# Keys of chunk 2 ahead of the scores of chunk 1, and a new order of VectorE's and ScalarE's work in step 1

## What was changed

TensorE computes the first tile of the keys of chunk 2 before the scores of chunk 1 and no longer behind them. VectorE's second step has a new order: `x1_low(2)` stands ahead of `w_low(WO, 1)`; `spread_first(1)` stands behind both `attn_low(0, ...)`; the two residuals and sums of the output of chunk 0 stand ahead of `q_bias(2)`, `k_bias(2)` and the rest; and `norm_stats(0, x_norm, 3)` and `k_bias(2)` stand behind `x2_low(0)`. On ScalarE `q_pads(2)` (padded queries) moves from the front of the second step to behind `x2_high(0)`, ahead of `x1_apply(3)`.

```diff
@@ -672,6 +672,8 @@
             def tensor_step(i):
                 if final(i - 1):
                     return last_tensor_step(i)
+                if first(i - 1):
+                    k_layer(2, "q", (0,))
                 score(i)
                 if final(i):
                     o_layer(i - 1, "v", i, (0,))
@@ -687,7 +689,6 @@
                     attend(0)
                     return
                 if first(i - 1):
-                    k_layer(2, "q", (0,))
                     turn_x1(2)
                     k_layer(2, "q", (1,))
                     q_layer(2, "v", 1)
@@ -907,11 +908,11 @@
                 attn_high(0, 1)
 
             def second_step():
-                q_pads(2)
                 x2_apply(0, 0)
                 attn_copy(1, (0,))
                 x2_apply(0, 1)
                 x2_high(0)
+                q_pads(2)
                 x1_apply(3)
                 ctx_high(3)
                 attn_copy(1, (1, 2, 3))
@@ -1224,26 +1225,26 @@
             def second_step():
                 scores_turn(1)
                 softmax_a(1)
+                x1_low(2)
                 w_low(WO, 1)
-                x1_low(2)
                 softmax_b(1)
                 k_turn(2, 0)
                 k_turn(2, 1)
-                spread_first(1)
                 attn_low(0, 0)
                 attn_low(0, 1)
+                spread_first(1)
                 q_turn(2, 0)
                 q_turn(2, 1)
-                q_bias(2)
-                k_bias(2)
                 o_residual(0, 0)
                 second_stats(0, 0)
                 o_residual(0, 1)
                 second_stats(0, 1)
-                norm_stats(0, x_norm, 3)
+                q_bias(2)
                 w_low(WF, 0)
                 w_low(WF, 1)
                 x2_low(0)
+                norm_stats(0, x_norm, 3)
+                k_bias(2)
                 v_bias(2, 0)
                 v_bias(2, 1)
                 f_residual(0, 0)
```

## The program it belongs to

```python
def reference(x, ctx, g_xattn, g_ffn, Wq, bq, Wk, bk, Wv, bv, Wo, bo, weight, scale, bias):
    # x, ctx: (4, 512, 512) float32; H, HD = 16, 32
    n = layernorm(x)
    Q = (n @ Wq.T + bq).reshape(4, 512, 16, 32)
    K = (ctx @ Wk.T + bk).reshape(4, 512, 16, 32)
    V = (ctx @ Wv.T + bv).reshape(4, 512, 16, 32)
    score = einsum('bshd,bsgd->bshg', Q, K)
    attn = einsum('bshg,bsgd->bshd', softmax(score), V).reshape(4, 512, 512)
    x = x + tanh(g_xattn) * (attn @ Wo.T + bo)
    return x + tanh(g_ffn) * (layernorm(x) @ (weight * scale[:, None]).T + bias)
```

## Baseline

| what | value |
|---|---|
| median time of 3 runs | 274.09 us (273.2 to 275.32) |
| the profiled execution's own time | 274.57 us |
| span of the profiled execution | 272.9 us |
| TensorE busy | 261.9 us (96%) |
| VectorE busy | 218.2 us (80%) |
| ScalarE busy | 154.3 us (57%) |
| GpSimd busy | 103.1 us (38%) |
| chain that ended last: TensorE, VectorE, ScalarE, issue | 49%, 23%, 9%, 9% |

### One profiled run, no edit

How to read it: one execution, slowest core, us unless ns; L and a number is a source line. 1 busy time by engine, 2 the same in 40 slices (tenths; PEclk the granted TensorE clock), 3 DMA queues, 4 the chain that set the end, 5 groups by cost and what they waited for, 6 DMA issues and landing times.

```text
span 272.9 us, 7912 instructions
## 1 busy us (share of the span) xinstructions
PE 261.9 (96%) x3124; PEld 214.1 (78%) x3124; DVE 218.2 (80%) x360; ACT 154.3 (57%) x351; POOL 103.1 (38%) x113
## 2 busy tenths in 40 slices
PE   7999898899999999999999999999999999979994
PEld 7778686788888888887788878887788888857874
DVE  3696999699929995699938997499956998799973
ACT  5465968663892639525691448816395257448310
POOL 3028631420590257301663217512473015413640
PEclk9999999999999999999999999999999999999999
DMA  6999790530476246350492434650444501241313
GB/s 226 377 281 341 157 239 5 135 101 0 156 241 192 35 156 208 140 115 7 167 287 81 73 130 142 228 106 9 154 139 135 115 17 62 79 79 43 113 41 116
DMA packets 57831, 37.04 MB, mean 136 GB/s; under 512 B 35920, under 2 KB 45392, under 8 KB 57808
## 3 DMA queue, kind: packets, MB, share of 16 engines
q1 hardware_dynamic: 57808, 36.73, 45.8%
HBM read 25.71 MB, written 11.01 MB: 135 GB/s over the span
## 4 chain that ended last, share of the span: by engine, by line
PE 49%; DVE 23%; ACT 9%; issue 9%; DMA 5%; POOL 2%; SPq 1%; DVEq 1%; ACTq 0%; POOLq 0%
PE acc L486 37%; ACT late L833 6%; PE attn_ps L486 4%; PE score_ps L621 3%; PE attn_ps L650 3%; DVE stats L988 3%; DMA raw_spare<-wo_t 3%; DMA late<-wv_t 2%; DVE spread L1136 2%; DVE turned L1089 2%; PE score_ps L524 1%; DVE xa_parts L969 1%; DVE late L1173 1%; DVE k_t L1049 1%; DVE x_parts L969 1%
## 5 line engine op out<-in xcount | busy, mean ns | idle before, releaser
L486 PE MATMUL acc<-wf_parts,x_parts 128*128 128x512 f32 (+1 forms) x204 | 46.0, 379 | 0.2 <-DVE late L1165 0.2
L1338 POOL TENSOR_TENSOR rstd<-var_eps,minus_half 128x2 f32<-128x2 f32 (+1 forms) x19 | 15.2, 799 | 78.7 <-DVE var_eps L999 78.7
L833 ACT ACTIVATE late<-attn_ps 32x256 f32<-32x256 f32 x108 | 40.6, 376 | 3.2 <-PE attn_ps L650 0.6
L486 PEld LDWEIGHTS acc<-wf_parts,x_parts 128*128 128x128 f32 x204 | 36.3, 188 | 7.7 <-ACT x_parts L731 1.0
L486 PE MATMUL acc<-wv_parts,ctx_parts 128*128 128x512 f32 x144 | 34.9, 395 | 0.0
L486 PE MATMUL acc<-wk_parts,ctx_parts 128*128 128x512 f32 x144 | 34.7, 395 | 0.0
L805 ACT ACTIVATE k_keys<-k_t,bk_keys 128x64 f32<-128x64 f32 x112 | 27.6, 341 | 12.3 <-DVE k_t L1049 12.0
L486 PEld LDWEIGHTS acc<-wk_parts,ctx_parts 128*128 128x128 f32 x144 | 26.5, 188 | 5.9
L486 PEld LDWEIGHTS acc<-wv_parts,ctx_parts 128*128 128x128 f32 x144 | 26.4, 188 | 5.4
L486 PE MATMUL acc<-wq_parts,x_parts 128*128 128x512 f32 x120 | 28.6, 393 | 0.0
L486 PE MATMUL attn_ps<-wo_parts,xa_parts 128*128 128x512 f32 x120 | 28.0, 389 | 0.0
(11 more groups left out here) (123 smaller groups left out, 466.8 us busy)
## 6 DMA issues: line engine op xcount, KB each, us to landing
x_norm<-x SPq DMA_DIRECT2D x8, 512.0 KB, 5.1
v_scratch<-v_or_norm SPq DMA_DIRECT2D x8, 512.0 KB, 3.5
v_keys<-v_scratch SPq DMA_DIRECT2D x16, 256.0 KB, 3.6
x_res<-x SPq DMA_DIRECT2D x8, 512.0 KB, 3.7
ctx_raw<-ctx_t SPq DMA_DIRECT2D x7, 512.0 KB, 4.9
out<-late SPq DMA_DIRECT2D x13, 256.0 KB, 2.0
x_scratch<-raw_spare SPq DMA_DIRECT2D x5, 512.0 KB, 3.0
raw_spare<-x_scratch SPq DMA_DIRECT2D x20, 128.0 KB, 2.7
```

Source lines behind the costliest of these rows:

```text
L486: last = pe.matmul(dst, left(a, k), right(b, k), start=(n == 0), stop=(n == len(terms) - 1))
L833: nc.scalar.activation(attn_rows(g, q), attn_block(g, q), ACT.Identity).then_inc(a_out, 1)
L1338: nc.gpsimd.tensor_tensor(rstd[which][:, t], var_eps[which][:, t], minus_half[:, t], ALU.pow).then_inc(n_rstd[which], count)
```

## Expected

The prediction took the chain of waits through ScalarE's and VectorE's in-order lists, from 75.5 to about 164 us, to set the pace. TensorE's 1.85 us gain is lost again, plus 2.4 to 2.9: 274.1 + 2.5 = 276.6 us, range 274.0 to 278.0.

## Timing with the edit

Slower: a run takes 1.4% more time than it did.

| kernel | median | runs | ratio to before, 95% interval |
|---|---|---|---|
| before | 273.23 us (271.77 to 278.33) | 14 | |
| after | 277.12 us (276.04 to 279.35) | 14 | 1.0144, 1.0118 to 1.0170 |

What follows compares the result with a forecast made beforehand.

Steps and rivals of the forecast that it cites:

- TensorE's stall would go, and be worth nothing: TensorE, scores(1): the 1.85 us issue stall goes with key matmuls ahead; TensorE gains about 1.85 us, then loses it again.
- 0.7 to 1.2 had been forecast: TensorE, scores(1): the scores themselves end some 0.7 to 1.2 us later, behind 3.04 us of key matmuls.
- x1_apply(3) would move 2.8 to 3.4 us, to 76.5 to 77.1: ScalarE, step 1: x1_apply(3), at 73.72 before, comes 2.8 to 3.4 us later, its sums now standing behind x2_low(0).
- the end of x2_low(0): VectorE, step 1: x2_low(0) ends at about 72.7 instead of 74.75, with TensorE up to 2 us earlier.
- The padded queries would hide under the wait for the sums: ScalarE, step 1: the moved padded queries, 2.19 us, hide under the wait ahead of x1_apply(3).
- x1_low(3) at about 97, TensorE waiting there, the loop giving nothing back: Start of step 2: x1_low(3) goes from 93.99 to about 97; TensorE loses 1.85 us and 2.4 to 2.9 more, never regained.
- The sum, +2.5 us: Whole kernel: 2.5 us added to 274.1 us, giving a forecast of 276.6 us.
- half a microsecond, as TensorE's slack at x1_low(3): TensorE, queries(3): about half a microsecond of slack before x1_low(3) is needed, 1.9 us after queries(3) start.
- the chances: Whole kernel: 0.07 faster by over 1%, 0.50 within 1%, 0.43 slower by over 1%.

## Afterwards

### Why the prediction was right, and where its sizes were off

The kernel became 3.9 us slower (277.12 us against 273.23, ratio 1.0144). The main cause is the place of VectorE's sums for the first layernorm of chunk 3 (`norm_stats(0, x_norm, 3)`), now behind `x2_low(0)`, the low parts of chunk 0's second layernorm. ScalarE's `x1_apply(3)`, which needs these sums, came 3.84 us later, and with it all that follows it on ScalarE and VectorE. Put back alone, with all else of the change kept, the sums brought the kernel to 274.02 us, not measurably different from before (ratio 1.0015, 0.9977 to 1.0053); moved alone in the kernel before, they took it to 278.17 us (ratio 1.0163, 1.0080 to 1.0246).

**TensorE's stall would go, and be worth nothing: right.** The 1.85 us without work inside scores(1) are gone, and the scores ended 0.67 us later, counted from the start of attention(0), TensorE's last work before step 1; 0.7 to 1.2 had been forecast. With the key tile's move alone the kernel took 273.82 us, no measurable change: TensorE waited 0.83 and 1.10 us further on, and ScalarE's x1_apply(3) came 0.28 us later, not earlier.

**x1_apply(3) would move 2.8 to 3.4 us, to 76.5 to 77.1: the mechanism right, the size too small.** It moved 3.84 us, from 73.72 to 77.56. The mis-sized term is the end of x2_low(0), put at about 72.7 by TensorE's gain alone; it was 73.45. Left out was what took the sums' place on VectorE. Beside the query bias and the low parts of weights, GpSimd's root and shift for the second tile of x2(0) took 1.46 and 1.70 us (0.56 and 0.27 in before, and again with the sums put back). So x2_apply(0) of that tile started only 0.43 us earlier than in before (70.57 against 71.00), TensorE idled 1.55 us for it, and TensorE's lead of about 2 us was mostly used up there. The Trainium skill, page "SBUF — State Buffer", section "Who interferes with whom", says that a VectorE instruction with two inputs in SBUF contends with a GpSimd instruction that reads SBUF, and that one with at most one such input, outside the two-port modes, does not. The traces agree: beside the sums, with one input, the root took 0.56 us; beside the bias or the low parts, with two, 1.46. How much of the 3.84 us is due to this was not measured by itself. By estimate it is at most 1.58 us, the 1.41 and 0.17 us that VectorE idled ahead of the two tiles of x2_low(0). It is not the loss by itself: with the sums put back x2_low(0) ended no earlier (29.20 us after the start of attention(0), against 29.09 with the whole change), and the loss was gone.

**The padded queries would hide under the wait for the sums: right.** ScalarE was done with them at 74.80 and then idled 2.75 us until x1_apply(3). Put back to the front of ScalarE's list, they made it slower still, 279.89 us.

**x1_low(3) at about 97, TensorE waiting there, the loop giving nothing back: right.** These low parts of chunk 3, which VectorE makes for TensorE's queries(3), came at 97.43, and TensorE, then half a microsecond ahead of before, waited 3.43 us for it. From there the shift is rigid: VectorE turned the scores at 87.52 and 119.43 us, a step of 31.91 us, against 84.07 and 115.99 in before, a step of 31.92 us; the last scores on TensorE started at 237.56 against 234.09.

**The sum, +2.5 us: too small by 1.4 us.** First, x1_low(3) came 3.44 us later, where about 3.0 had been forecast. Second, the prediction took off half a microsecond, as TensorE's slack at x1_low(3). That failed: counted from the start of attention(0), VectorE's turn of the scores shifted by 3.70 us, and the whole of it reached the end (3.65 us, worked out as 276.3 - 44.36 less 272.9 - 44.61). TensorE's slack at this one wait was no slack of the chain itself: in before the chain of waits ran on over VectorE, GpSimd and ScalarE, and not over TensorE, up to about 164 us. The slack was soon used up. Queries(3), cut in two by the wait, took 5.92 us instead of 5.60, and the transposes that wait for ScalarE's second-layernorm output of chunk 1 took 1.36 us instead of 1.15, so that the values of chunk 3 began at 104.59 instead of 101.15, the full 3.44 us later. Third, the two profiled spans differ by 3.4 us and the medians by 3.9; no trace shows where this last half microsecond arises. That the time of 276.6 us lay only 0.5 us below the measured 277.12 was partly luck: the median of before was 274.09 us when it was made and is 273.23 over all 14 runs. And the chances leaned to the wrong side of 1%: 0.50 stood on a change within 1%, and it was 1.4%.

### What to carry to other kernels

When a short piece of work is moved back in an engine's in-order list, ask which piece now stands ahead of it and what that one waits for. Sums whose input had long been loaded (its load was issued at 52.60 us, the sums started at 73.37) were put behind low parts that wait for work of GpSimd, ScalarE and TensorE, and everything that needed the sums moved with them. A stall removed from an engine that is 96% busy gains nothing if the chain that it feeds is held by two engines that are 80% and 57% busy: follow the chain of waits, not the busy share. And after any reordering of VectorE look at what GpSimd does beside the moved instructions, since the small operations that get longer there can be on the chain.

### What the hardware showed unexpectedly

- GpSimd's tiny operations of 128 x 1 elements lengthened by a factor of 2.6 (root, 0.56 to 1.46 us) and 6 (shift, 0.27 to 1.70 us) while VectorE ran the query bias and the low parts of the weights beside them; with the sums back beside them they took 0.56 and 0.27 us again.
- The same root for two tiles, on the way to x1_apply(3), took 1.57 us beside the key bias, which the change had put right behind the sums, and 0.71 us with the sums alone moved, where the value bias, with one input in PSUM, stood there.
- The stall inside scores(1) sat behind the same 40 matmuls in before (1.85 us) and with the sums alone moved (1.30 us), and was absent in all four kernels that have the key tile between attention(0) and scores(1). The records call it issue; what causes it was not shown.
